# Four graph-attention tiles moved later, six operand copies moved from VectorE to ScalarE, and a new static order for a two-graph, four-layer kernel

### What is the reference?

```python
# layer 0: 8-head attention over a symmetric mask, then a feed-forward net with its own layernorms
allowed = (adj > 0) | (adj.T > 0) | eye
attn = softmax(where(allowed, (q * scale) @ k.T, -inf))      # 8 heads, head size 16
x1 = layernorm(x + (attn @ v) @ Wo.T + bo) * g1 + b1
y  = layernorm(x1 + relu(x1 @ W1.T + c1) @ W2.T + c2) * g2 + b2
# layer 1: relation r = 1..4, a 0/1 mask each
y  = sum_r (adj == r) @ x @ weight[r] + bias
# layer 2: graph attention, one head
e  = leaky_relu(s1[:, None] + s2[None, :], 0.2);  y = softmax(where(adj > 0, e, NEG)) @ (x @ W)
# layer 3: graph attention, four heads of 32
e  = leaky_relu(l_src + l_dst, 0.2);  y = softmax(where(adj == 1, e, NEG)) @ h   # per head
```

### Which lines change?

Five things change. (1) The six casts that fill `select` from the identity are issued on ScalarE, ahead of its planned steps, in place of VectorE. (2) With `HELD = 3`, the four layer 3 tiles of graph 0 in row block 3 may be masked only after the last layer 2 tile of graph 1 has been. (3) The matmuls of `rel` (layer 1) are split by halves of the nodes: a part reads one half's operand and waits for it alone, so a relation has six steps of two matmuls in place of three of four. (4) The planner's earliest times for `sym` (one for each of four, 9.5 to 17.0 in place of 11.6) and for the layer 0 scores of heads 4 to 7 of graph 0 (23.2 in place of 26.9) are changed. (5) `URGENCY`, `HASTE` and `SLACK`, which only steer the order, have new values throughout.

```diff
-    "rel": {TENSOR: 0.86},
+    "rel": {TENSOR: 0.44},
-RELEASE = {("qk", 0): 4.7, ("v", 0): 6.0, ("sym", 0): 11.6, ("b3w", 0): 17.0, ...
+RELEASE = {("qk", 0): 4.7, ("v", 0): 6.0, ("b3w", 0): 17.0, ...
+SYM_RELEASE = (9.5, 12.5, 15.0, 17.0)
+HELD = 3
+PARTS = 3 * HALVES
...
-            for part in range(3):
-                rel = add("rel", b, 3 * r + part, *[split[half, part] for half in range(HALVES)], ("rel_masks", b, r), part and rel,
-                          r and ("rel", b, 3 * (r - 1) + part))
+            for k in range(PARTS):
+                rel = add("rel", b, (r, k), split[divmod(k, 3)], ("rel_masks", b, r), k and rel, r and ("rel", b, (r - 1, k)))
...
-                mask = add("mask", b, tile, ("targets_out", b, 1 + h), mask)
+                held_back = ("mask", 1, (2, 1, 0, C - 1)) if b == 0 and c >= HELD else None
+                mask = add("mask", b, tile, ("targets_out", b, 1 + h), mask, held_back)
...
+    if stage == "sym":
+        return SYM_RELEASE[n]
     if stage == "score" and b == 0 and n[2] >= G0:
-        return 26.9
+        return 23.2
...
-HASTE = 177
-SLACK = 0.028
+HASTE = 513
+SLACK = 0.055
...
-                for half in range(HALVES):
-                    pe.wait_ge((y0_hi, y0_mid, y0_lo)[part][b][half], 1)
-                for c in range(C):
+                pe.wait_ge((y0_hi, y0_mid, y0_lo)[part][b][half], 1)
+                for c in range(C)[chunks_of(half)]:
                     ins = nc.tensor.matmul(ps[:], y0_parts[:, part, c, :], rel_masks[:, r, c, :],
...
         @block.scalar
+            act.wait_ge(pool_const, 2)
+            act.wait_ge(select_cleared, 1)
+            for side in range(2):
+                for part in range(3):
+                    n, rows = rows_of(side, part)
+                    nc.scalar.activation(select[:, side, part, :, rows, :],
+                                         ident.rearrange("p (d h) -> p h d", d=DH)[:, 0:G0].unsqueeze(2)
+                                         .broadcast_to([P, G0, n, DH]), ACT.Copy).then_inc(select_ready, 1)
...
         @block.vector
             dve.wait_ge(pool_const, 2)
-            dve.wait_ge(select_cleared, 1)
-            for side in range(2):
-                for part in range(3):
-                    n, rows = rows_of(side, part)
-                    nc.vector.tensor_copy(select[:, side, part, :, rows, :],
-                                          ident.rearrange("p (d h) -> p h d", d=DH)[:, 0:G0].unsqueeze(2)
-                                          .broadcast_to([P, G0, n, DH])).then_inc(select_ready, 1)
-
             nc.vector.tensor_copy(ident_h[:], ident[:]).then_inc(ident_h_ready, 1)
```

More of the change, by code:

```diff
@@ L65 @@
     "score": {TENSOR: 0.22}, "turn": {TENSOR: 0.48}, "sum": {TENSOR: 1.02}, "ctx": {TENSOR: 0.62}, "ctxT": {TENSOR: 0.32},
-    "wo": {TENSOR: 0.55}, "x1T": {TENSOR: 0.27}, "up": {TENSOR: 0.87}, "down": {TENSOR: 0.88}, "rel": {TENSOR: 0.86},
+    "wo": {TENSOR: 0.55}, "x1T": {TENSOR: 0.27}, "up": {TENSOR: 0.87}, "down": {TENSOR: 0.88}, "rel": {TENSOR: 0.44},
     "relout": {TENSOR: 0.88}, "y1T": {TENSOR: 0.26}, "targets": {TENSOR: 0.48}, "targets3": {TENSOR: 0.48}, "wh": {TENSOR: 0.52},
@@ L87 @@
 HOP = 0.2
-RELEASE = {("qk", 0): 4.7, ("v", 0): 6.0, ("sym", 0): 11.6, ("b3w", 0): 17.0, ("qk", 1): 15.0, ("v", 1): 15.0, ("adj_sum", 1): 41.0,
+RELEASE = {("qk", 0): 4.7, ("v", 0): 6.0, ("b3w", 0): 17.0, ("qk", 1): 15.0, ("v", 1): 15.0, ("adj_sum", 1): 41.0,
            ("rel_masks", 0): 73.0, ("rel_masks", 1): 82.0, ("load_adjT", 0): 60.0, ("wo", 0): 30.0, ("residual1", 0): 66.0, ("down", 0): 68.0,
@@ L172, in all_needs @@
             add("residual2", b, half, y0)
-            split[half, 0] = add("split_hi", b, half, y0, of_last("rel", 3 * R - 1))
+            split[half, 0] = add("split_hi", b, half, y0, of_last("rel", (R - 1, PARTS - 1)))
             split[half, 1] = add("split_mid", b, half, add("split_rest", b, half, split[half, 0]))
@@ L177, in all_needs @@
         for r in range(R):
-            add("rel_masks", b, r, None if b else ("load_adjT", b, 0), ("rel", 0, 3 * r + 2) if b else ("score", 0, (0, *head_block(T0 - 1))), ("stats", b, (1, 0)))
+            add("rel_masks", b, r, None if b else ("load_adjT", b, 0), ("rel", 0, (r, PARTS - 1)) if b else ("score", 0, (0, *head_block(T0 - 1))), ("stats", b, (1, 0)))
         for r in range(R):
-            for part in range(3):
-                rel = add("rel", b, 3 * r + part, *[split[half, part] for half in range(HALVES)], ("rel_masks", b, r), part and rel,
-                          r and ("rel", b, 3 * (r - 1) + part))
+            for k in range(PARTS):
+                rel = add("rel", b, (r, k), split[divmod(k, 3)], ("rel_masks", b, r), k and rel, r and ("rel", b, (r - 1, k)))
             outs.append(add("rel_out", b, r, rel, of_last("relout", (HALVES - 1, 1))))
@@ L209, in all_needs @@
         for h in range(H3):
-            add("targets_out", b, 1 + h, add("targets3", b, 1 + h, *scores), ("rel", b, 3 * R - 1) if b else None)
+            add("targets_out", b, 1 + h, add("targets3", b, 1 + h, *scores), ("rel", b, (R - 1, PARTS - 1)) if b else None)
         outs = []
@@ L297, in opens @@
         return stage, (f"{stage}_out", 0)
-    if stage == "rel" and n % 3 == 0:
-        return f"rel{n // 3}", ("rel_out", n // 3)
+    if stage == "rel" and n[1] == 0:
+        return f"rel{n[0]}", ("rel_out", n[0])
     return None
@@ L307, in closes @@
     if stage == "rel":
-        return f"rel{n // 3}" if n % 3 == 2 else None
+        return f"rel{n[0]}" if n[1] == PARTS - 1 else None
     use = opens(stage, b, n)
@@ L342, in name_of @@
         return f"{stage} of layer {n[0]}"
+    if stage == "rel":
+        return f"rel of half {n[1] // 3}"
     if stage in BY_HALF:
@@ L453 @@
 URGENCY = {
-    "adj_sum": 94.5, "adj_sum 0": 29, "adj_sum 1": -71, "augment": -19.5, "augment 0": -5.5, "augment 1": 291,
-    "b3w": 49, "b3w 0": 251.5, "b3w 1": 359, "bias0": 218, "bias0 0": 77, "bias0 1": -5, "block_norm": -36.5,
-    "block_norm 0": 184.5, "block_norm 1": -369, "block_rstd": -83, "block_rstd 0": 422.5, "block_rstd 1": 47,
[30 rows of a table removed]
-    "qk_lo 1": -90.5, "qk_mid": 419, "qk_mid 0": -99, "qk_mid 1": -124, "qk_rest": -316, "qk_rest 0": -386,
-    "qk_rest 1": -109.5, "rel": 248, "rel 0": -33.5, "rel 1": 294, "rel_masks": -190, "rel_masks 0": -319,
-    "rel_masks 1": -119, "rel_out": -409.5, "rel_out 0": 257.5, "rel_out 1": -170, "relout of half 0": 119,
[10 rows of a table removed]
-    "score of layer 0 1": 188, "select": -34.5, "select 0": 28, "select 1": 185.5, "select_out": -337.5,
[36 rows of a table removed]
+    "adj_sum": 865, "adj_sum 0": 122.5, "adj_sum 1": -874, "augment": 1472, "augment 0": 94, "augment 1": 640.5,
+    "b3w": 1051.5, "b3w 0": 1400, "b3w 1": 847, "bias0": 1338, "bias0 0": 1540, "bias0 1": -77.5,
+    "block_norm": 1338.5, "block_norm 0": 1170.5, "block_norm 1": -757, "block_rstd": 586, "block_rstd 0": 890.5,
[26 rows of a table added]
+    "prelu of layer 3 1": -123.5, "prep": -1192.5, "prep 0": 13, "prep 1": -343, "prep_out": -1870.5,
[3 rows of a table added]
+    "qk_hi 0": -946.5, "qk_hi 1": 597.5, "qk_lo": -1106.5, "qk_lo 0": 749.5, "qk_lo 1": -93.5, "qk_mid": -155,
+    "qk_mid 0": -225.5, "qk_mid 1": -792.5, "qk_rest": -1052, "qk_rest 0": -436.5, "qk_rest 1": -1505.5,
+    "rel of half 0": 512, "rel of half 0 0": -133, "rel of half 0 1": -383, "rel of half 1": 352.5,
+    "rel of half 1 0": -325, "rel of half 1 1": 281, "rel_masks": -1697, "rel_masks 0": -1324.5,
+    "rel_masks 1": -604, "rel_out": -149, "rel_out 0": -713, "rel_out 1": -144, "relout of half 0": 111,
[11 rows of a table added]
+    "select_out": -1264, "select_out 0": -206, "select_out 1": 144.5, "split_hi of half 0": 31,
[11 rows of a table added]
+    "sums_out 1": 57, "sym": 474, "sym 0": -57, "sym 1": 149, "targets": 86.5, "targets 0": 602, "targets 1": 510,
[24 rows of a table added]
 SPARED = 0
-HASTE = 177
-SLACK = 0.028
+HASTE = 513
+SLACK = 0.055
 PLANNED, USES = plan()
@@ L1074, in rel_step @@
             def rel_step(b, n):
-                r, part = divmod(n, 3)
-                ps = begin(b, f"rel{r}") if part == 0 else work[WORK.index((b, f"rel{r}")) % 2]
+                r, k = n
+                half, part = divmod(k, 3)
+                ps = begin(b, f"rel{r}") if k == 0 else work[WORK.index((b, f"rel{r}")) % 2]
                 pe.wait_ge(rel_masks_ready[b], r + 1)
-                for half in range(HALVES):
-                    pe.wait_ge((y0_hi, y0_mid, y0_lo)[part][b][half], 1)
-                for c in range(C):
+                pe.wait_ge((y0_hi, y0_mid, y0_lo)[part][b][half], 1)
+                for c in range(C)[chunks_of(half)]:
                     ins = nc.tensor.matmul(ps[:], y0_parts[:, part, c, :], rel_masks[:, r, c, :],
-                                           start=(part == c == 0), stop=(part == 2 and c == C - 1))
-                if part == 2:
```

(2 more changed lines are left out.)

### Where does the old version spend its time?

The page is one execution under the profiler, slowest core; times in us unless marked ns, Lnnn a source line. Parts: engine busy times, 40 slices in busy tenths (PEclk is TensorE's granted clock), DMA queues, the critical chain, the costliest instruction groups (busy, mean ns, idle before and its releaser), DMA issues.

```text
span 217.6 us, 5357 instructions; the slowest of 8 cores (212.3 to 217.6 us)
## 1 busy us (share of the span) xinstructions
PE 190.9 (88%) x1819; PEld 140.6 (65%) x1819; DVE 179.1 (82%) x538; ACT 162.4 (75%) x334; POOL 50.8 (23%) x81
## 2 busy tenths in 40 slices
PE   7899779999999999999999796999898878768571
PEld 2357536678778887547988694655887656446460
DVE  7779839999989999953837989999899973696993
ACT  2676929989989988652957951799997940999960
POOL 8025005970121323000220352400032231000111
PEclk9999969999999999999999998899999997967998
DMA  3949997599975000000000000000000000000001
GB/s 97 199 133 114 168 202 189 114 105 116 140 162 79 2 3 3 3 0 3 0 3 0 0 5 0 0 0 5 0 5 12 15 24 0 0 5 2 0 15 36
DMA packets 8458, 10.64 MB, mean 49 GB/s; under 512 B 1296, under 2 KB 7184, under 8 KB 8432
## 3 DMA queue, kind: packets, MB, share of 16 engines
q1 hardware_dynamic: 5712, 7.02, 16.5%
q0 software_dynamic: 2432, 2.89, 9.1%
q10 hardware_dynamic: 288, 0.39, 0.6%
HBM read 10.30 MB, written 2.10 MB: 57 GB/s over the span
## 4 chain that ended last, share of the span: by engine, by line
PE 45%; DVE 19%; ACT 12%; issue 12%; DMA 6%; SPq 2%; POOL 1%; DVEq 0%; POOLq 0%; ACTq 0%
PE tr_ps L955 13%; PE acc_ps L968 6%; PE work_ps L1082 5%; DVE masked L1413 5%; PE work_ps L1062 5%; DMA stack<-parts_d 4%; ACT probs L1215 4%; ACT masked L1272 3%; PE scores_ps L999 3%; PE work_ps L1051 3%; DVE probsT L1419 3%; DMA parts_d<-scratch 2%; PE tr_ps L976 2%; SPq L717 2%; PE acc_ps L1102 2%
## 5 line engine op out<-in xcount | busy, mean ns | idle before, releaser
L955 PE MATMUL tr_ps<-ident,probs 128*128 128x128 f32 x416 | 63.1, 282 | 8.5 <-ACT probs L1215 5.4
L955 PEld LDWEIGHTS tr_ps<-ident,probs 128*128 128x128 f32 x416 | 49.0, 144 | 20.6 <-ACT probs L1215 9.4
L1210 ACT ACTIVATE probs<-masked,negmax 128x512 f32<-128x512 f32 x64 | 44.0, 723 | 3.7 <-DVE negmax L1413 3.5
L1413 DVE CUSTOM_DVE_ANT_0 masked<-scores_ps,bias 128x512 f32<-128x512 f32 x51 | 34.2, 686 | 10.1 <-PE scores_ps L999 7.8
L1220 ACT ACTIVATE probsT<-tr_ps 128x512 f32<-128x512 f32 x63 | 35.8, 593 | 5.7 <-PE tr_ps L955 4.9
L839 POOL TENSOR_TENSOR rstd<-mv,half_neg 128x2 f32<-128x2 f32 x16 | 12.5, 782 | 74.4 <-DVE mv L1447 74.2
L1419 DVE COPY probsT<-tr_ps 128x512 f32<-128x512 f32 x41 | 27.7, 686 | 2.3 <-PE tr_ps L955 1.9
L1215 ACT ACTIVATE probs<-masked 128x512 f32<-128x512 f32 x40 | 28.5, 716 | 0.5
L1413 DVE CUSTOM_DVE_ANT_0 masked<-stack,adj_s 128x512 f32<-128x512 f32 x32 | 21.7, 687 | 4.1 <-issue 2.0
L1082 PE MATMUL work_ps<-stack,y_parts 128*128 128x512 bf16 x96 | 23.0, 379 | 0.5 <-ACT y_parts L1254 0.5
L1272 ACT ACTIVATE masked<-masked,st 128x513 f32<-128x513 f32 x32 | 21.9, 719 | 0.5 <-DVE masked L1413 0.3
(11 more groups left out here) (212 smaller groups left out, 327.8 us busy)
## 6 DMA issues: line engine op xcount, KB each, us to landing
stack<-parts_d SPq DMA_DIRECT2D x42, 64.0 KB, 4.1
parts_d<-scratch SPq DMA_DIRECT2D x12, 128.0 KB, 4.0
adj_s<-adj_in POOLq DMA_DIRECT2D x2, 512.0 KB, 11.1
adjT_s<-adjT_in POOLq DMA_DIRECT2D x2, 512.0 KB, 12.1
rest_s<-rest_w_in SPq DMA_DIRECT2D x1, 901.0 KB, 6.8
more_s<-more_w_in SPq DMA_DIRECT2D x1, 578.0 KB, 11.6
x_s<-x_in SPq DMA_DIRECT2D x2, 256.0 KB, 14.9
out<-x_s SPq DMA_DIRECT2D x8, 64.0 KB, 1.5
```

What stands on the lines that cost most here:

```text
L955: ins = nc.tensor.transpose(tr[t % 2][:, c * P:(c + 1) * P], probs[:, t % DEEP, c * P:(c + 1) * P], ident[:])
L1210: nc.scalar.activation(probs[:, t % DEEP, :], masked[:, t % DEEP, 0:N], ACT.Exp, bias=negmax[:, t:t + 1], scale=-1.0).then_inc(exp_done, 1)
L1413: nc.vector.tensor_tensor_reduce(out=masked[:, t % DEEP, 0:N], in0=src, in1=bias[:, c, :], scale=scale, scalar=BIG, op0=ALU.add, op1=ALU.m ...
```

### How long did it take before?

| | us |
|---|---|
| time, median of 2 runs | 219.55 (218.95 to 220.15) |
| the profiled execution's own time | 219.71 |
| its span on the slowest core | 217.6 |
| spans of the eight cores | 212.3 to 217.6 |

### Did it help?

Faster: a run takes 1.2% less time than it did.

| | before | after |
|---|---|---|
| time, median | 219.61 us (10 runs) | 216.57 us (11 runs) |
| ratio, 95% interval | | 0.9876 (0.9847 to 0.9905) |
| the profiled execution's own time | 219.71 us | 217.04 us |
| span, slowest core | 217.6 us | 214.9 us |
| span, median of the cores | 214.6 us | 213.2 us |

A forecast was written before the change was run, and what follows sets the result against it. From about 150 us, a full ScalarE, then graph 1's short dependent layer 2 to 3 steps, were taken to bound the kernel. 219.55 - 3.5 (held tiles) + 0.5 (casts) - 0.2 (rest) = 216.35; predicted 216.3 us, within 212.5 to 220.0.

The forecast's parts named there:

- the likeliest class: The forecast's chances for the whole kernel's time: faster by over 2% 0.33, within 2% 0.60, slower by over 2% 0.07.
- three terms: Parts of the forecast sum: 3.5 us gained by holding tiles, 0.5 us lost by moving casts, 0.2 us gained by the rest.
- The held tiles: Four graph 0 layer 3 tiles move from ScalarE's full 150 to 165 us into idle 175 to 188: 3.5 us gain.
- The step that failed: Graph 1, layer 2 to 3: 5.7 us of moved work fits 7.7 us of ScalarE idle; over half, 3.5 us, gained.
- a discount on the gain: 5.7 us cut to 3.5: other waits of graph 1's chain take over, and held tiles sometimes stand ahead of dependent steps.
- its strongest way to a slower kernel: Held tiles ahead of graph 1's layer 2 to 3 steps, late-head scores ahead of bridging work: about 222.5 us.
- The new priorities and relations by halves: Reordering and split relation matmuls, across the kernel: move no work off an engine, a further gain of 0.2 us.
- The casts: At the opening, casts on ScalarE end at 5.96 us, 0.6 late for q's first split: 0.5 us added.
- VectorE's pace: At the opening, the casts were taken to need on ScalarE the 3.02 us they took on VectorE, ending at 5.96.

### Why was the prediction right, and where its steps were not?

The prediction gave 216.3 us within 212.5 to 220.0, and 216.57 us was measured. The direction, the size and the likeliest class (within 2%) were right. The account behind the number held only in part, and that the sum came out within 0.3 us is luck: each of its three terms missed.

**Main cause.** The gain belongs to no part alone. It comes from a new static order, with the four tiles held back, in which the parts do not cost what they cost in the old one. Each structural part in the kernel before, with its old priorities, brought nothing or cost time: held tiles 1.0105 (0.9998 to 1.0211) times the time of before, relations by halves 1.0032 (0.9989 to 1.0075), both 1.0139 (1.0072 to 1.0206). With the new priorities, the casts and the earliest times for `sym` on top of both it is 0.9876 (0.9847 to 0.9905). The hold is needed in that order: the changed kernel without it had 1.0116 (1.0046 to 1.0187). That the halves are needed was not tried, as no kernel had the new priorities without them.

The gain shows in the slowest core, which sets the time. Over many runs the slowest core took 216.0 and 215.3 us before (two series) and 214.6 us after, while the median core took 213.6 and 213.4 before and 213.4 after. In one series, where the changed kernel ran with its casts on VectorE, its slowest core took 2.0 us less than that of the kernel before and its median core 0.4 us less. The pair of profiled runs says 1.4 us for the median core and 2.7 us for the slowest, but its run before was a long one: median core 214.6. The cores that are missing after are those with a low clock. Before, 46 of 264 cores had a mean granted clock under 0.97, and they took some 2 us longer than the others; after, 0 of 96 had.

**The held tiles: 3.5 us of gain, expected from moving 5.7 us of ScalarE's work out of a full stretch into an empty one.** The work moved as described: ScalarE's busy time fell from 14.96 to 11.36 us between 150 and 165 and rose from 5.27 to 11.18 us between 175 and 188. In the new order the hold is worth more than the term: in one series on one chip, the changed kernel without it had 1.0116 times the time of the kernel before, and with it 0.9927 (the two differ also in the engine of the casts, which made no difference that could be shown). That is 1.9%, or some 4.1 us. But the gain is not of the hold: the kernel before took 218.37 us in that series, and with the four tiles held back and nothing else 220.64. The step that failed is the one that counted filled idle time as time won. Between the last layer 2 slope and the layer 3 features the chain is short dependent steps, and the tiles that fill the engines also stand ahead of those steps in the fixed order. That stretch took 8.5 us before and 9.8 after, and 12.7 where the hold alone was added. One can see it on the slowest core: the exponential of the last layer 2 tile started 0.81 us after its slope before, and 2.65 us after it in the changed kernel, with a layer 3 slope and a copy between them. The prediction named this as a discount on the gain and as its strongest way to a slower kernel. With the old priorities that way is what happened, with a time of 220.64 us where the prediction had put 222.5.

**The new priorities and relations by halves: 0.2 us.** This is the worst-sized term. "Moves no work off an engine" was true and beside the point: order is what the change is about. From both structural parts under the old priorities, at 1.0139, to the changed kernel, at 0.9876, is 2.6%, or some 5.7 us, an estimate since the two ratios were measured in two series. The other differences between these two are the place of the casts, which made none that could be shown, and the planner's earliest times. Of those the one for the late heads' scores changes no engine's order, and the four for `sym` were not tried alone. How the gain splits among hundreds of priority values was not tried and stays open.

**The casts: 0.5 us of loss.** None was seen, though the runs cannot exclude one of this size. The kernel before with the casts on ScalarE had 217.38 us, 1.0033 (0.9987 to 1.0079) times the kernel before. The changed kernel with the casts back on VectorE had 0.9927 (0.9886 to 0.9968), no better than the changed kernel itself. What the trace does show is that q's first split hardly moved on the median core: it ended at 7.1 us before and at 7.2 with the casts on ScalarE alone, not 0.6 us later. The step took core 0 alone, on which q's product was early and its first split ended at 6.0 us. On the other cores of the same run that split ended between 6.6 and 8.2 us, as its product was late there. The term was also computed from the wrong start. It took the table load to stay at 1.66 us, but with a cast as the first activation it went behind that cast's wait, to 2.83, and the casts ended at 6.64 us and not at 5.96. And "VectorE's pace" was not VectorE's own: of its 3.02 us the first cast took 1.93, alongside two memsets of GpSimd, and the other five 0.27 to 0.33 us each. The late start made the delay larger than predicted, the late products on most cores made it smaller, and what was left was 0.1 us.

**What the prediction did not have.** The spread of the cores. In the profiled run before, TensorE fell to the lower clock level for a part of the stretch from 125 to 140 us on 3 of 8 cores. Over all profiled runs that happened on 11 of 32 cores in the four kernels without relations by halves and on 0 of 40 in the five with them. In the latter the first halves of graph 1's relations start at about 130 us, not 138, in a stretch where TensorE had idle time. Over all runs that the ratios go by, the mean granted clock of a core was under 0.97 on 70 of 440 cores without the halves and on 8 of 296 with them. That the halves keep the clock up is borne out by these counts. How much of the slowest core's gain it is was not isolated, and the halves alone did not lower the time: the cores with a mean clock of 0.97 or more took 214.2 us with them, against 213.2 in the kernel before in the same series. So the likely reading, argued and not shown by a run of its own, is that the halves take away the slow cores and the new order takes away what the halves cost.

### What carries over to other kernels?

Read a filler's worth at the point where the last dependent chain starts, not from the idle time that it fills: here the end lay 32.5 to 34.1 us behind one semaphore in the medians of all nine kernels, and holding four tiles back filled the same idle stretch with a gain of some 4.1 us in one order and a loss of 2.3 us in another. In a statically ordered kernel a structural change and its priorities are one change; a part tried under the old order can lose (1.0139) where under its own order it wins (0.9876). On several cores, look at an opening on all of them before a delay of half a microsecond is priced: the core with the longest span had the earliest q. And do not read a gain of a microsecond from one profiled run of each kernel: here the median core's 1.4 us all but vanished over 33 runs of the kernel before.

### What did the runs show of the hardware?

A cast of 128 by 128 elements on VectorE took 0.22 us in the kernel before, at 5.79 us, and 2.08 us in the changed one, from 2.66 to 4.74. GpSimd's two memsets of `V` ran from 2.81 to 4.67 us, so the cast ended just behind them; it did the same in two other kernels with the casts on ScalarE. In the kernel before, the first of the six casts ran in the same place and took 1.93 us, to 4.79, and the other five 0.27 to 0.33 us each, 3.02 us in all; the same six took 2.50 to 2.52 us on ScalarE. The Trainium skill, page "SBUF — State Buffer", section "SBUF: two separate sides", says that GpSimd and a VectorE instruction in a mode that uses two ports share a pair of ports under an exclusive lock, and that the one that starts second is blocked. The trace agrees in kind: the cast was held for about 1.9 us across both memsets, though it is recorded as starting 0.15 us ahead of the first; small memsets of GpSimd had begun at 2.62 us. In which mode the cast ran is not in the trace.

ScalarE's first table load stands directly ahead of the first activation and behind that activation's waits. It ran at 1.66 us when the first activation waited for TensorE, and at 2.83 us when it waited for VectorE's clearing. The Trainium skill, page "ScalarE: Activation LUTs", section "Step-by-step: what each stage is for", states that the compiler places the load right before the activation that needs it. By "What ACT_TABLE_LOAD costs" of the same page the load takes about 1283 ns; the trace agrees with 1.28 us.
